# Self-attention by score bank: row maxima and exponentials per bank, projections in the resting score bank, and layer-norm scaling on GpSimd

### What is the reference?

```python
q = (x @ Wq.T + bq).reshape(B, S, H, HD).transpose(0, 2, 1, 3)     # H = 64, HD = 64
k = (x @ Wk.T + bk).reshape(B, S, HK, HD).transpose(0, 2, 1, 3)    # HK = 8, repeated 8 times
v = (x @ Wv.T + bv).reshape(B, S, HK, HD).transpose(0, 2, 1, 3)
scores = jnp.where(allowed, jnp.einsum('bhqd,bhkd->bhqk', q, k) * scale, neg)
probs = jax.nn.softmax(jnp.concatenate([scores, sink], axis=-1), axis=-1)[..., :-1]
o = jnp.einsum('bhqk,bhkd->bhqd', probs, v).transpose(0, 2, 1, 3).reshape(B, S, H * HD)
x = _layernorm(x + o @ Wo.T + bo)
# then cross attentions, experts, a relative attention and feed-forward parts
```

### What was edited?

The row maxima are taken for each score bank by itself, and the exponentials of the first bank wait only for that bank's maxima. ScalarE takes the first bank's exponentials ahead of rounding the late values and copying the transposed probabilities. The other work moves to behind the late values and ahead of the queries, into the score bank that rests in that step. The turned x is now an input of its own, loaded by DMA, rounded by ScalarE and split by GpSimd; its transposes leave TensorE and its two VectorE passes are gone. GpSimd, not VectorE, subtracts the mean and scales by the reciprocal deviation of the normed tiles. The order of VectorE's copies and some step numbers change with it. The host lays out the turned x (`x_turned`). The diff, cut to its core:

```diff
         pool.tensor_tensor(self.rstd[:, n, :, :], self.var_eps[:, n, :, :], every(self.g.minus_half), ALU.pow).then_inc(self.rstd_ready, 1)
 
-    def dve_scale(self, dve, blk, n, out, src, width):
-        dve.wait_ge(self.rstd_ready, blk * self.per + n + 1)
+    def pool_scale(self, pool, blk, n, out, src, width):
+        pool.wait_ge(self.rstd_ready, blk * self.per + n + 1)
         for k in range(self.seqs):
-            ins = dve.tensor_scalar(cols(out, k, width), cols(src, k, width), self.mv[:, n, k, 0:1], self.rstd[:, n, k, 0:1], ALU.subtract, ALU.mult)
+            ins = pool.tensor_scalar(cols(out, k, width), cols(src, k, width), self.mv[:, n, k, 0:1], self.rstd[:, n, k, 0:1], ALU.subtract, ALU.mult)
         return ins
 
...
@@ -247,15 +248,16 @@
         nxg_ready, keys_b_ready, con_g_ready, keys_d_ready = (sem(n) for n in ("nxg_ready", "keys_b_ready", "con_g_ready", "keys_d_ready"))
 
 
-        Y_COPY, Y_BACK, X_STEP, OWN_STEP = 5, 6, 2, 14
-        K_STEPS, V_STEPS = {3: 0, 4: 1}, {8: 0, 10: 1}
+        Y_COPY, Y_BACK, OWN_STEP = 5, 6, 14
+        X_ROUND, X_REST = 0, 2
+        K_STEPS, V_STEPS = {8: 0, 10: 1}, {4: 0, 12: 1}
 
 
         CONTEXT, INPUT, MIDDLE, LAST = range(4)
-        FINISH_DVE = {0: [("nx", 2)], 1: [("stats", 1, CONTEXT)], 3: [("con", 1)], 7: [("stats", 1, INPUT)], 9: [("x1", 1)],
-                      11: [("stats", 1, MIDDLE)], 12: [("n1", 1)], 15: [("stats", 1, LAST)]}
-        FINISH_POOL = {0: [("nxg", 2)], 1: [("keys_b", 2), ("rstd", 1, CONTEXT)], 3: [("con_g", 1)], 5: [("keys_d", 1)], 7: [("rstd", 1, INPUT)],
-                       11: [("rstd", 1, MIDDLE)], 12: [("n1g", 1)], 13: [("xc", 1)], 15: [("rstd", 1, LAST)]}
+        FINISH_DVE = {1: [("stats", 1, CONTEXT)], 7: [("stats", 1, INPUT)], 10: [("stats", 1, MIDDLE)], 15: [("stats", 1, LAST)]}
+        FINISH_POOL = {0: [("nx", 2)], 1: [("nxg", 2), ("rstd", 1, CONTEXT)], 3: [("keys_b", 2), ("con", 1)], 4: [("con_g", 1)], 5: [("keys_d", 1)],
+                       7: [("rstd", 1, INPUT)], 8: [("x1", 1)], 10: [("rstd", 1, MIDDLE)], 11: [("n1", 1)], 12: [("n1g", 1)], 13: [("xc", 1)],
+                       15: [("rstd", 1, LAST)]}
 
         def finish_of(stages, u):
             blk, i = divmod(u, STEPS)
...
@@ -285,14 +285,16 @@
 
         turn_of = {}
         first_banks = {("k", 0, 0): p_s[:, 0, :], ("k", 0, 1): p_s[:, 1, :], ("q", 0, 0): p_s[:, 2, :], ("q", 0, 1): p_t[:, 0, :],
-                       ("v", 0, 0): p_t[:, 1, :]}
+                       ("v", 0, 0): p_t[:, 1, :], ("v", 0, 1): p_o[:, :]}
+        resting = {}
 
         def book_all():
             queries = [("q", 0, 0), ("q", 0, 1), ("q", 1, 0)]
-            others = [("x", 0), ("k", 0, 0), ("k", 0, 1), ("v", 0, 0), ("v", 0, 1)]
+            others = [("k", 0, 0), ("k", 0, 1), ("v", 0, 0), ("v", 0, 1)]
             for u in range(N + STEPS):
                 if other_work(u):
                     others.append(other_work(u))
+                    resting[other_work(u)] = p_s[:, 2 * ((u + 1) % 2), :]
                 if next_q(u):
                     queries.append(("q",) + next_q(u))
...
@@ -330,11 +332,11 @@
         score_bank = lambda u, r: 1 if r == 0 else 2 * (u % 2)
         slot = lambda u, r: r if u % 2 else 1 - r
 
-        def score_tiles(u, first, width):
-
-            one = p_s[:, u % 2:u % 2 + 2, first[0]:first[0] + width]
-            parts, banks, columns = one.ap
-            return bass.AP(one.tensor, one.offset, (parts, banks, (first[1] - first[0], 2), columns))
+        def score_tiles(u, r, first, width):
+
+            one = p_s[:, score_bank(u, r), first[0]:first[0] + width]
+            parts, columns = one.ap
+            return bass.AP(one.tensor, one.offset, (parts, (first[1] - first[0], 2), columns))
 
...
@@ -386,6 +388,10 @@
                     sp.dma_start(x_block(blk).rearrange("s (b n) -> s b n", b=PER),
                                  t["x"][blk * PER:(blk + 1) * PER].rearrange("b s n -> s b n")).then_inc(x_loaded[blk % X_RING], 16)
 
+                def load_xT(blk):
+                    need(sp, x_split, blk - 1)
+                    sp.dma_start(xT_raw[:, blk % 2, :], t["x_turned"][blk]).then_inc(xT_loaded[blk % 2], 16)
+
...
 
+                def x_rest(blk):
+
+                    pool.wait_ge(x_rounded, blk + 1)
+                    raw, high, low = xT_raw[:, blk % 2, :], xT[0][:, blk % 2, :], xT[1][:, blk % 2, :]
+                    pool.tensor_tensor(low, raw, high.bitcast(F32), ALU.subtract).then_inc(x_split, 1)
+
+                x_rest(0)
+
                 def finish(stage, blk, which):
 
                     b = blk * PER
                     W = g.W
                     if stage == "rstd":
                         norm.pool_rstd(pool, blk, *which)
+                    if stage == "x1":
+                        norm.pool_scale(pool, blk, INPUT, x_block(blk), res, DM).then_inc(x1_ready, 1)
+                    if stage == "con":
+                        need(pool, con_g_ready, blk)
+                        norm.pool_scale(pool, blk, CONTEXT, con, cols(g.context, blk, PER * DC), DC).then_inc(con_ready, 1)
+                    if stage == "n1":
+                        need(pool, n1g_ready, blk)
+                        norm.pool_scale(pool, blk, MIDDLE, n1, x_block(blk), DM).then_inc(n1_ready, 1)
+                    if stage == "nx":
+                        need(pool, nxg_ready, blk)
...
@@ -521,10 +551,10 @@
                 def exps(u, r):
                     par = u % 2
                     if r == 0:
-                        act.wait_ge(shift_ready, 2 * (u + 1))
                         for k in (0, 1):
                             need(act, pt_made[k], pt_count(u - 1) if u >= P_RING else 0)
                         need(act, rden_ready, u - 1)
+                    act.wait_ge(shift_ready, 2 * u + r + 1)
                     s, k = p_s[:, score_bank(u, r), :], slot(u, r)
...
@@ -545,16 +575,30 @@
                     need(act, early_ready, u - 4)
                     act.activation(probsT[:, u % 2, 1, at], p_t[:, 1, at], ACT.Copy).then_inc(pt_copied[1], 1)
 
+                def x_round(blk):
+
+                    act.wait_ge(xT_loaded[blk % 2], 16 * (blk // 2 + 1))
+                    if blk >= 2:
+                        act.wait_ge(made("q"), turn_of["q", (blk - 1) * NP - 1, 1] + 1)
+                        for n in (0, 1):
+                            wait_made(act, ("k", blk - 2, n))
+                            wait_made(act, ("v", blk - 2, n))
+                    act.activation(xT[0][:, blk % 2, :], xT_raw[:, blk % 2, :], ACT.Copy).then_inc(x_rounded, 1)
+
+                x_round(0)
                 for i in range(4):
                     round_weights(i)
                 for u in range(N + V_LAG + 1):
+                    if u < N:
+                        exps(u, 0)
+                    if 0 <= u - V_LAG < N:
+                        late_round(u - V_LAG)
                     if any(pt_parts(u)):
                         pt_copy(u)
-                    if 0 <= u - V_LAG < N:
-                        late_round(u - V_LAG)
                     if u < N:
-                        exps(u, 0)
                         exps(u, 1)
+                    if u < N - STEPS and u % STEPS == X_ROUND:
+                        x_round(u // STEPS + 1)
                     if u in split_at:
...
@@ -626,13 +662,13 @@
                     ch = 4 * (pair % NP) + 2 * n
                     add_column(qT[:, pair % 2, n * 2 * W2:(n + 1) * 2 * W2], what, bq[:, ch:ch + 2]).then_inc(queries_free, 1)
 
-                def shifts(u):
-                    par = u % 2
-                    dve.wait_ge(scores_done, 4 * (u + 1))
-                    need(dve, ex_ready, 2 * (u - 1))
-                    by_slot = lambda first: shift[:, par, first:first + 4].rearrange("p (k g) -> p k g", k=2)
-                    dve.tensor_reduce(by_slot(0), score_tiles(u, LATE_SINK, L_W), X_AXIS, ALU.max, negate=True).then_inc(shift_ready, 1)
-                    dve.tensor_reduce(by_slot(4), score_tiles(u, EARLY_SINK, E_W), X_AXIS, ALU.max, negate=True).then_inc(shift_ready, 1)
+                def shifts(u, r):
+                    par, at = u % 2, 2 * slot(u, r)
+                    if r == 0:
+                        dve.wait_ge(scores_done, 4 * (u + 1))
+                        need(dve, ex_ready, 2 * (u - 1))
+                    dve.tensor_reduce(shift[:, par, at:at + 2], score_tiles(u, r, LATE_SINK, L_W), X_AXIS, ALU.max, negate=True)
+                    dve.tensor_reduce(shift[:, par, 4 + at:4 + at + 2], score_tiles(u, r, EARLY_SINK, E_W), X_AXIS, ALU.max, negate=True).then_inc(shift_ready, 1)
 
                 def denoms(u):
                     par = u % 2
...
                         yT_copy(blk - 1)
-                    if other_work(u):
-                        other_copy(other_work(u))
                     if u < N:
-                        shifts(u)
+                        shifts(u, 0)
+                        shifts(u, 1)
```

(57 more changed lines are left out.)

### What does the profiler show before the change?

One profiled execution on the slowest core, in us unless ns is written; L12 is line 12 of the kernel. 1 busy time (PEld: TensorE's weight loads), 2 busy tenths in 40 slices (PEclk: granted clock), 3 DMA queues, 4 the chain that ended last, 5 costly groups with the idle time before them and its releaser, 6 DMA issues. The chain is left out here.

```text
span 1648.0 us, 60095 instructions; the slowest of 8 cores (1629.5 to 1648.0 us)
## 1 busy us (share of the span) xinstructions
PE 1461.6 (89%) x23220; PEld 1152.1 (70%) x23220; DVE 1081.9 (66%) x2632; ACT 1106.1 (67%) x5218; POOL 933.6 (57%) x1399
## 2 busy tenths in 40 slices
PE   5789999999999999999999999998497796997693
PEld 4567777777777777777777777776274484887472
DVE  4567777777777777777777777776453342435455
ACT  3678888888888888888888888887163352333362
POOL 1456777767777677776777767777332132332030
PEclk8999999999999999999999999999698677898796
DMA  7000000000000000000000000001203500000000
GB/s 174 8 6 8 9 6 12 9 9 9 7 11 10 8 9 7 10 9 8 10 7 10 9 8 9 8 7 31 62 1 111 163 1 1 1 1 1 1 1 7
DMA packets 31818, 32.07 MB, mean 19 GB/s; under 512 B 6512, under 2 KB 26928, under 8 KB 31024
## 3 DMA queue, kind: packets, MB, share of 16 engines
q1 hardware_dynamic: 31536, 28.23, 6.4%
HBM read 23.76 MB, written 0.26 MB: 15 GB/s over the span
## 5 line engine op out<-in xcount | busy, mean ns | idle before, releaser
L531 ACT ACTIVATE room<-a_s,a_shift 128x129 f32<-128x129 f32 (+1 forms) x2048 | 666.1, 360 | 25.5 <-DVE a_shift L635 25.4
L488 POOL TENSOR_TENSOR room<-room,a_rden 128x516 f32<-128x516 f32 (+1 forms) x512 | 416.8, 835 | 319.4 <-DVE a_rden L641 319.4
L531 ACT ACTIVATION_READ_ACCUMULATOR room<-a_s,a_shift 128x1 f32 x2048 | 462.4, 226 | 0.0
L634 DVE TENSOR_REDUCE a_shift<-a_s 128x4 f32<-128x516 f32 x256 | 178.1, 696 | 194.7 <-PE a_s L831 179.5
L546 ACT ACTIVATE room<-a_pt 128x512 f32<-128x512 f32 (+1 forms) x257 | 153.1, 596 | 188.9 <-PE a_pt L864 187.5
L831 PE MATMUL a_s<-a_keys_queries 64*64 64x128 f32 (+1 forms) x8192 | 226.5, 249 | 0.0
L498 POOL TENSOR_TENSOR a_oT_l<-room,a_oT_h 128x256 fp32r<-128x256 f32 x256 | 187.3, 732 | 20.5
L831 PEld LDWEIGHTS a_s<-a_keys_queries 64*64 64x64 f32 x8192 | 197.9, 135 | 0.0
L762 PE MATMUL a_work<-a_xT_h,a_wq_h 128*128 128x256 f32 x508 | 170.5, 336 | 9.7 <-DVE a_keys_queries L608 8.3
L608 DVE TENSOR_TENSOR a_keys_queries<-a_work,a_bq 128x512 f32<-128x512 f32 x254 | 172.8, 680 | 8.2 <-PE a_work L762 1.8
L876 PE MATMUL a_po<-room,a_v 128*64 128x256 f32 x1024 | 167.5, 405 | 5.2 <-DVE a_v L621 3.2
(11 more groups left out here) (449 smaller groups left out, 3149.5 us busy)
## 6 DMA issues: line engine op xcount, KB each, us to landing
a_early_v<-a_v SPq DMA_DIRECT2D x64, 64.0 KB, 2.0
a_x<-x SPq DMA_DIRECT2D x16, 128.0 KB, 2.4
w_f_w<-L_ffn_w1T SPq DMA_DIRECT2D x1, 2048.0 KB, 10.1
w_f_w<-L_ffn_w3T SPq DMA_DIRECT2D x1, 2048.0 KB, 16.4
w_g_keys<-L_attn_keys SPq DMA_DIRECT2D x1, 2048.0 KB, 9.8
nx_all<-L_attn_WqT SPq DMA_DIRECT2D x1, 1536.0 KB, 12.1
room<-L_xattn_a_li_w SPq DMA_DIRECT2D x5, 256.0 KB, 6.0
nx_all<-L_attn_WqT SPq DMA_DIRECT2D x2, 256.0 KB, 7.4
```

The lines of the kernel that those rows point to most:

```text
L488: ins = pool.tensor_tensor(tiles, tiles, rden[:, u % 2, seg:seg + 4].rearrange("p (h a) -> p h a", a=1).broadcast_to([128, 4, width]), ALU ...
L531: ins = act.activation(probs[:, u % P_RING, to:to + width], s[:, first:first + width], ACT.Exp, bias=shift[:, par, seg:seg + 1], accum_out ...
L634: dve.tensor_reduce(by_slot(0), score_tiles(u, LATE_SINK, L_W), X_AXIS, ALU.max, negate=True).then_inc(shift_ready, 1)
```

### How fast was the old version?

| | before |
|---|---|
| median of 3 executions | 1648.64 us (1648.23 to 1662.78) |
| the profiled execution: its own time, its span | 1649.79 us, 1648.0 us |
| TensorE (PE) busy, share of span | 1461.6 us, 89% |
| VectorE (DVE) busy | 1081.9 us, 66% |
| ScalarE (ACT) busy | 1106.1 us, 67% |
| GpSimd (POOL) busy | 933.6 us, 57% |
| row maxima on VectorE, 128x516 and 128x260, mean of one | 0.70 us, 0.42 us |
| scaling of a normed tile on VectorE (L150), mean of one, 100 to 1140 us | 0.50 to 0.52 us |
| 100 to 1140 us: PE busy of 1040 us; granted clock | 1008.92 us; 1.00 |
| 100 to 1140 us: PE idle before the scores' first matmul, released by ScalarE | 28.5 us in 143 waits |

### Faster or slower?

Faster: a run takes 2.9% less time than it did.

The changed kernel takes 1604.7 us (median of 6; 1649.3 for the kernel before beside it): ratio 0.9707, interval 0.9660 to 0.9754, faster. The profiled executions span 1600.5 and 1648.0 us. Some executions are left out of the ratio, since one die showed a lower clock in them, so it is not the quotient of the two medians (0.9730).

The account below looks back on a forecast made before the run. TensorE, 97% busy, bounds the self-attention with one wait, for the first bank's exponentials; 4.30 less 4.08 us a step over 256 steps is 56 us, 80% counted, 45 us less: 1604 us, range 1590 to 1630.

Parts of the forecast that it names:

- this loop and its cut: Self-attention step: first exponentials wait behind the late values' rounding, itself behind TensorE's matmuls; cut, the scores' wait should vanish.
- a loss of 0.32 us: TensorE, last product at 624.60 to scores at 625.04, less a pitch of 0.12 us; idle column shows 0.17.
- TensorE's quiet step: TensorE's need in a step without other work: 628.15 - 625.04 + 6 x 0.12 = 3.83 us.
- other work was put at 0.25 us a step: TensorE's other work, by the pitch of its matmuls: some 4 us per block, 0.25 us a step.
- the mean step before any reserve: TensorE's 3.83 us for a quiet step plus 0.25 us of other work: 4.08 us.
- 4.30 was read for the kernel before: Step length from GpSimd's 484 divisions, two a step: 242 steps in 1040 us, 4.30 us each.
- The reserve of 20%: Only 80% of the 56 us counted, since steps with other work or norms may keep a wait: 45 us less.
- the 56: Whole gain in us before reserve: a difference of 0.22 us a step over 256 steps.
- about 3.1 us into the step: End of ScalarE's first-bank exponentials, after 0.9 us of scores, 0.6 of maxima and 1.2 of exponentials.
- a gap of 1.04 us a step: GpSimd's idle time before a step's divisions, 251.7 / 242 us, expected mostly to fit a pair of scalings.
- The way in which the kernel was to become slower: GpSimd scalings of 1.2 us overrun the gap by 1.4 us in 64 steps: 1694 us; slower by over 1%, 0.05.
- VectorE's relief: VectorE loses the x split and the scalings and gains two short reductions; no gain in time was given.

### Why was the prediction right?

The forecast was 1604 us, the measured time 1604.7 us.

**The cause.** The main cause of the gain is ScalarE's order within a step, and the other work's new place is what makes that order pay. In the kernel before, ScalarE rounded the late values ahead of the first score bank's exponentials; TensorE made those values in the middle of the same step and needed the exponentials for its next scores. In the kernel before, TensorE's late values of one step end at 623.26 us, right ahead of their rounding on ScalarE at 623.31:

```profile
...
622.61 0.65 PE L876 MATMUL a_po<-room,a_v 128*64 128x256 f32 x4
...
```

That loop set a quiet step (one without other work) at 4.17 us; cut, the step is TensorE's own work, 3.92 us. With only ScalarE's old order put back into the changed kernel, quiet steps took 4.22 us and the kernel 0.9974 of the time before, where the changed kernel takes 0.9707. The prediction named this loop and its cut, and that holds. What the loaded turned x is worth by itself was not tried; with everything of the change but ScalarE's order the kernel gained 0.26%.

**What it left out.** The prediction said that the order cuts the loop and priced the other work (keys and values, turning the output back, own tokens) by its matmuls alone. It didn't ask what comes later by the new order: the late values are rounded 3.2 us into the step instead of 2.4, and other work that uses their bank, ahead of the scores, must wait for them. With ScalarE's order alone in the kernel before, steps with other work grew from 4.2 to 4.6 us to 5.0 to 5.7 us and the kernel took 1.0459 of the time before; with the other work back ahead of the scores, in its old bank, in the changed kernel it took 1.0085. That the whole came out right although this step was not reasoned is luck: the change happened to have both parts.

**The terms of the sum.** The prediction took 0.12 us from the last product to the scores as the unhindered distance and so read a loss of 0.32 us in a quiet step; that join takes 0.21 us even with no wait, so 0.23 us of the 0.44 was to be had. TensorE's quiet step was put at 3.83 us and takes 3.92; other work was put at 0.25 us a step and adds 0.19; 4.08 was forecast for the mean step before any reserve and 4.11 came (4.30 was read for the kernel before, and it is 4.29). The reserve of 20%, 11 us of the 56, was for waits that would stay, and had none to cover: TensorE waits 1.7 us for ScalarE from 100 to 1000 us. That it matched what the mis-sized terms took away (0.22 us a step forecast, 0.18 measured, 11 us over 256 steps) is luck. The first block, which lost 8 us (88.9 to 80.6), was counted like the others, at some 3 us, and the part behind the last scores takes 4 us more. That part is likely longer because the last scaling of a normed tile starts 31.0 instead of 27.0 us behind the last scores: with the scalings back on VectorE it started 26.5 to 27.7 us behind them over the cores, and what follows the scores took 494 to 498 us, against 496 to 504 in four other variants with the scalings on GpSimd, two of them on that chip and two on another. Of the 47.5 us between the profiled spans, 42 lie in the steps behind the first block, 8 in the first block and 1 ahead of it, and 4 are given back. The medians differ by 44.6 us; by the ratio of 0.9707 the gain is 48 us.

**Maxima by bank.** The prediction has the first bank's exponentials end about 3.1 us into the step, from 0.9 us of scores, 0.6 of maxima and 1.2 of exponentials; these terms add up to 2.7. The maxima start 1.19 us after the scores, the exponentials 0.74 us later and take 1.40: 3.33 us, still in time for scores that start 3.91 us into the step. It did not ask whether the joint reductions over both banks would do: with them in the changed kernel most quiet steps take 3.90 us too, yet the kernel takes 0.9808 of the time before, 1.0% more than with maxima by bank. That lies in a longer first block and in one step of each block (4.36 us in place of 4.01), in which TensorE waits for GpSimd's divisions. With the maxima by bank, but the exponentials waiting for both banks, a quiet step takes 4.02 us and the kernel 0.9883.

**GpSimd.** The prediction put one scaling of a normed tile on GpSimd at 0.46 us, or 0.9 if this form is slower, in a gap of 1.04 us a step ahead of the divisions. It takes 0.80 us, a pair 1.58, which is more than the gap of one step, yet it costs next to nothing: the idle time ahead of the divisions fell from 251.7 to 92.1 us, and only one step of a block is longer for it, 4.01 us against 3.94 with the scalings on VectorE. The way in which the kernel was to become slower, scalings of 1.2 us each that hold up the probabilities, did not come about. VectorE's relief brought nothing: with the scalings back on VectorE the kernel takes 0.9702 of the time before, the same.

### What carries over to other kernels?

When one engine is 97% busy and still waits once in each step, follow that wait around to where it closes on itself, and compare the loop's length with the engine's own work in the step; the difference is the most that cutting the loop can give there (here 4.17 against 3.92 us). Moving one operation forward moves another back: list what now comes later and who needs it, since here the reordering by itself made the kernel 4.6% slower, and the whole change, in which the work that depended on the delayed operation has another place and another bank, made it 2.9% faster. Take an engine's unhindered step from starts of neighbouring instructions at each kind of join, not from one pitch.

### What did the runs show of the hardware?

GpSimd took 0.80 us for a one-input scaling of 128x128 with two scalars per row, and 0.46 us for a two-input product of the same size; the scaling of 128x64 took 0.58 us. The Trainium skill, GPSIMD Engine Reference, section 4.1 Engine selection, says that one-input elementwise work is roughly at line rate there and two-input work about twice as slow as on VectorE. These times do not agree for this form: one input was the slower on GpSimd, and VectorE took a median of 0.47 us for it (0.34 to 0.89) with the scalings moved back to it.
